# Three stages of a graph-and-attention layer: fp32 products against sums of one-pass products

## The chip, the cores and the metric

One core of a Trainium2 chip runs the whole kernel. The metric is device microseconds (us) from launch to end, as the median of several runs; lower is better. PE is the matrix engine (TensorE), DVE the VectorE, ACT the ScalarE, POOL the GpSimd engine, SP the engine that issues most transfers.

## What is computed

The input is 3125 node rows of 256 numbers and 50,000 weighted edges sorted by destination. Cut to what matters:

```python
xn = layernorm(x)
agg = segment_sum(edge_weight[:, None] * xn[src], dst)       # 50,000 edges
gnn = xn @ w_self.T + agg @ w_neigh.T;  gnn /= max(norm(gnn), eps)
Q, K, v = elu(xn @ Wq) + 1, elu(xn @ Wk) + 1, xn @ Wv         # 8 heads of 32
msg = (Q @ (K.T @ v)) / (Q @ K.sum(0))                        # per head
msg = layernorm(msg @ Wm) * g1 + b1
h = relu(concat([xn, msg]) @ W1) @ W2                         # W1 is 512 x 512
x = x + gnn + xn + layernorm(h) * g2 + b2
y = layernorm(x)
gates = softmax(relu(y @ rw1 + rb1) @ rw2 + rb2) -> best 2 of 6, softmax of them
out = x + sum over 6 experts of gate * (three 256 x 256 layers on y)
```

All of it is held to fp32 quality.

## The kernel before

There are 25 tiles of 125 rows, in 5 groups of 5, and later 7 slabs (four of 4 tiles, three of 3). Every engine runs through one list of steps, `ORDER`, made when the kernel is built: `planned()` yields the steps, `with_quads()` adds up the costs in `COST` and `cost()` and puts a step G (one quad, 512 edges) in wherever the sum says that the quad's gathered rows should have landed. There are 98 quads. Letters of steps:

- D(n): transpose tile n of the normalised rows on PE, ACT copies it into `xnT`. K(n): keys and values of the tile, `xnT` by `wkv_sb` (512 columns) on PE; ACT makes exponential, relu and values from it; DVE's `key(n)` joins them in `rowB`. V(n): K.T @ v on PE. z, w: DVE adds 1280 elements wide to `resid`.
- Per group g: Q, A, T, M (queries, attention, transpose, Wm), S (DVE's norm of the message), N (transpose and gain into `colD`), H(g, 0 to 7) (the first W1 layer: four steps for the first three tiles, 375 columns, and four for the last two, 250 columns; each has a half on `xnT` and a half on `colD`), P (W2), R (DVE's last norm and the sum into `resid`).
- Per slab s: J (graph part), L (DVE), X (transpose), r and l (router), s and e (DVE's and ACT's pieces of softmax and choice of two experts), g (gates transposed), E(s, expert, layer, half), o (DVE's low part of a hidden layer), Y (third layer, added to `resid` by DVE).

POOL gathers: four indirect transfers for a quad, in a ring of four quads; so it can be at most four quads ahead of PE. Between them it splits the 18 expert matrices into a high part (`ew_hl`, type fp32r) and a low part. `SPLIT_AFTER` says after which quad POOL may wait for an expert's matrices, and two are split per quad. A step G on PE is the quad's sums (L853) and then `place_sums` of the quad before it (L746), which waits until DVE has added the window before that one to `accT`.

`product()` (L738) multiplies two operands that are each held as high and low part: high by high, high by low, low by high, each a product of type fp32r. Experts and router use it. K, Q, H, P and J are plain fp32 products; the trace shows each of them as two matmul records.

The first stage: SP loads x; DVE takes means and variances (L1083, L1086), ACT, POOL and DVE normalise (L957, L643, L1096), SP writes the rows for the gathers. Then DVE copies two edge lists out of PSUM (L1126), reads a flag and builds the one-hot rows of two quads (L1168 to L1174), before it enters `ORDER`. PE waits for the edge lists and the flag ahead of K(2) (`start_of_edges`).

## Time and profile before

| | |
|---|---|
| median of 3 runs | 883.12 us (879.43 to 884.18) |
| profiled execution | 883.56 us, span of its instructions 881.5 us |
| share of the span in which PE is busy | 90% |
| mean granted TensorE clock | 0.98 of full speed |
| moved | 76.69 MB, mean 87 GB/s |

The span is the time from the first to the last instruction; 2.06 us of the execution lie outside it. A matmul's shown duration includes its way through the array, so the rate of a row of matmuls is read from the distance between starts, not from durations.

### The profile page before, as it was taken

The page shows a single profiled execution, that of the slowest core. Times are in us where ns is not written, and L with a number is a line of the kernel's source. Part 1 is how long each engine was busy: PE and PEld are TensorE (multiplying, and loading weights), DVE is VectorE, ACT ScalarE, POOL GpSimd, SP SyncE. Part 2 cuts the span into 40 slices and gives each one's busy share as a digit, 9 for nine tenths or more (in the row PEclk, how much of TensorE's full clock was granted, in tenths as well). Part 3 has the DMA queues.
Part 4 walks back from the last instruction along what each step waited for, and adds up shares of the span by engine and source line. Part 5 has one row for each costly group of instructions (what it writes and reads, how often), then busy time and mean ns, then how long its engine had stood idle before and what let it go on. Part 6 is the DMA issues. An engine that isn't in the chain of part 4 may idle for free.

```text
span 881.5 us, 14192 instructions
## 1 busy us (share of the span) xinstructions
PE 794.2 (90%) x4652; PEld 606.4 (69%) x4652; DVE 527.0 (60%) x1780; ACT 382.9 (43%) x881; POOL 444.9 (50%) x455
## 2 busy tenths in 40 slices
...
GB/s 223 234 79 171 232 92 63 93 87 105 106 100 98 97 108 107 73 155 99 86 91 78 125 102 97 103 143 93 93 1 41 1 3 39 2 18 1 8 12 17
DMA packets 41083, 76.69 MB, mean 87 GB/s; under 512 B 8291, under 2 KB 26383, under 8 KB 41012
## 3 DMA queue, kind: packets, MB, share of 16 engines
...
## 4 chain that ended last, share of the span: by engine, by line
PE 72%; DVE 18%; issue 4%; ACT 3%; DMA 1%; POOL 1%; DVEq 0%; ACTq 0%; SPq 0%
PE ps_big L738 12%; PE ps_row L738 12%; PE ps_big L836 10%; PE ps_agg L746 6%; PE ps_agg L853 6%; PE ps_big L771 5%; PE ps_row L843 4%; DVE h_hl L1392 4%; PE ps_tr L870 2%; PE ps_row L817 2%; PE ps_att L870 2%; PE ps_big L792 2%; PE ps_agg L738 2%; PE ps_att L801 2%; PE ps_row L781 1%
## 5 line engine op out<-in xcount | busy, mean ns | idle before, releaser
L668 POOL DMA_INDIRECT msg<-xn_rows,srcT x392 | 391.9, 1000 | 161.4 <-issue 109.3
L738 PE MATMUL ps_row<-ew_hl,h_hl 128*125 128x256 f32 x900 | 123.3, 290 | 20.2 <-DVE h_hl L1392 19.4
L1392 DVE TENSOR_TENSOR h_hl<-h_whole,h_hl 128x500 fp32r<-128x500 f32 (+1 forms) x168 | 101.5, 629 | 61.5 <-ACT h_whole L1049 49.6
L738 PEld LDWEIGHTS ps_row<-ew_hl,h_hl 128*125 128x125 f32 x900 | 113.9, 188 | 32.4 <-issue 27.8
L1048 ACT ACTIVATE h_hl<-ps_big,eb_sb 128x500 fp32r<-128x500 f32 (+1 forms) x146 | 93.8, 643 | 83.6 <-PE ps_big L738 78.4
L738 PE MATMUL ps_big<-h_hl,ew_hl 128*128 128x500 f32 (+1 forms) x504 | 112.6, 372 | 4.6 <-DVE h_hl L1392 4.6
L738 PEld LDWEIGHTS ps_big<-h_hl,ew_hl 128*128 128x128 f32 x504 | 89.4, 188 | 16.8 <-issue 7.1
L1049 ACT ACTIVATE h_whole<-ps_big,eb_sb 128x500 f32<-128x500 f32 (+1 forms) x146 | 92.9, 636 | 0.0
L1400 DVE SCALAR_TENSOR_TENSOR resid<-ps_row,gates_all,resid 125x256 f32<-125x256 f32 x150 | 72.2, 482 | 29.1 <-PE ps_row L738 25.6
L738 PE MATMUL ps_big<-x_hl,ew_hl 128*128 128x500 f32 (+1 forms) x372 | 89.3, 388 | 0.3
L1017 ACT COPY sums<-ps_agg 128x256 f32<-128x256 f32 x98 | 36.6, 373 | 114.3 <-PE ps_agg L746 114.2
L746 PEld LDWEIGHTS ps_agg<-spread_hot,sums 128*128 128x128 f32 x392 | 51.5, 191 | 46.5 <-issue 46.5
L1189 DVE TENSOR_TENSOR accT<-accT,ps_agg 128x128 f32 x98 | 28.0, 285 | 89.9 <-PE ps_agg L746 85.6
L738 PEld LDWEIGHTS ps_big<-x_hl,ew_hl 128*128 128x128 f32 x372 | 67.0, 191 | 14.0 <-ACT h_whole L1049 3.3
L746 PE MATMUL ps_agg<-spread_hot,sums 128*128 128x64 f32 x392 | 64.8, 288 | 6.0 <-DVE accT L1189 6.0
L853 PE MATMUL ps_agg<-msg,onehot 128*32 128x256 f32 x784 | 63.1, 393 | 5.2 <-DMA msg<-xn_rows,srcT 4.7
L771 PE MATMUL ps_big<-wkv_sb,xnT 128*125 128x512 f32 x100 | 50.6, 630 | 9.0 <-issue 9.0
L836 PE MATMUL ps_big<-xnT,w_sb 128*128 128x375 f32 (+1 forms) x160 | 51.0, 442 | 7.1 <-ACT colD L999 7.1
L836 PE MATMUL ps_big<-colD,w_sb 128*128 128x375 f32 (+1 forms) x160 | 49.9, 434 | 0.0
L1005 ACT ACTIVATE hid<-ps_big 128x375 f32<-128x375 f32 (+1 forms) x40 | 17.3, 432 | 72.6 <-PE ps_big L836 72.6
L843 PE MATMUL ps_row<-w_sb,hid 128*125 128x256 f32 x200 | 47.3, 380 | 0.0
L836 PEld LDWEIGHTS ps_big<-xnT,w_sb 128*128 128x128 f32 x160 | 29.5, 195 | 16.4 <-issue 9.4
...
## 6 DMA issues: line engine op xcount, KB each, us to landing
msg<-xn_rows,srcT POOLq DMA_INDIRECT x392, 2.8
...
```

The source lines that it names most:

```text
L668: nc.gpsimd.indirect_dma_start(out=msg[:, place, :], out_offset=None, in_=xn_dram[:, :], in_offset=bass.IndirectOffsetOnAxis(ap=srcT[:, q ...
L738: last = nc.tensor.matmul(out, w, x, start=(k == 0), stop=(k == len(steps) - 1))
L746: last = nc.tensor.matmul(ps_agg[:, 1, k * WIN:(k + 1) * WIN], sums[:, k * 128:(k + 1) * 128], spread_hot[:, q % RQ, :], start=True, stop= ...
L771: last = nc.tensor.matmul(bank[0:TR, :], xnT[:, c, n * TR:(n + 1) * TR], wkv_sb[:, c, :], start=(c == 0), stop=(c == KC - 1))
L836: last = nc.tensor.matmul(bank[:, 0:n * TR], w1_sb[:, c, m * 128:(m + 1) * 128], col, start=(c == 0), stop=(c == 2 * KC - 1))
L843: last = nc.tensor.matmul(bank[0:TR, 0:D], hid[:, c, k * TR:(k + 1) * TR], w2_sb[:, c, :], start=(c == 0), stop=(c == H1 - 1))
L853: last = nc.tensor.matmul(ps_agg[HOT * c:HOT * (c + 1), 0, 0:D], onehot[:, q % RQ, c, :], msg[:, (q % RQ) * QC + c, :], start=True, stop=True)
L1017: nc.scalar.copy(sums[:, :], ps_agg[:, 0, 0:D]).then_inc(s_part, 1)
L1048: nc.scalar.activation(hi[:, 0, m, 0:w], bank[:, 0:w], ACT.Relu, bias=bias)
L1049: nc.scalar.activation(whole[:, 1, m, 0:w], bank[:, 0:w], ACT.Relu, bias=bias).then_inc(s_ev["E"], 1)
L1392: nc.vector.tensor_tensor(out=hl[:, 1, m, 0:w], in0=whole[:, 1, m, 0:w], in1=hl[:, 0, m, 0:w].bitcast(F32), op=ALU.subtract).then_inc(lo, 1)
L1400: nc.vector.scalar_tensor_tensor(out=resid[:, n, :], in0=bank[0:TR, 0:D], scalar=gates_all[:, n, e:e + 1], in1=resid[:, n, :], op0=ALU.mul ...
```

## The change

1. K: `wkv` is split into `wkv_hi` (ACT) and `wkv_lo` (POOL, between its normalised tiles 9 and 10), and each transposed tile into two parts in `xk_hl`, two tiles deep: ACT copies the high part and then `xnT`, DVE subtracts (`low_columns`). K is now six one-pass products of 512 columns in place of two fp32 products. ACT's copies for tile n wait until K(n-2) has read its place.
2. H: W1's half on `xnT` is split (step c) and the group's columns are split into `xg_hl` (step x): ACT copies, DVE subtracts, 376 and 250 columns in two chunks each. The half on `xnT` is six one-pass products per step in place of two fp32 products; the half on `colD` stays. SP loads that half of W1 only when all of K has been done. Steps c and x(0) stand right behind S(0), x(g+1) behind N(g+1, 0).
3. The copies of the two edge lists go from DVE to ACT, ahead of its first normalised tiles; PE's wait for the flag goes from K(2) to K(4).
4. Of slab 0's softmax, s1, s2, e1 and s3 go from in front of the first expert to behind its first and second layer.
5. SP loads `xn_slab` for slab 1 right before the matrices of expert 2, no longer ahead of all.
6. Costs in the planner: K from 1.73 to 1.45, H from 2.54 and 1.71 to 2.35 and 1.6. So quads move: the last quad ahead of P(4, 4) is G52 where it was G55, and fewer quads stand in front of each later stage (6 in place of 8 ahead of K(24), 48 for 51 ahead of J(0, 0), 54 for 58 ahead of E(0, 0)).

```diff
-    COST = {"D": 0.22, "K": 1.73, "V": 0.45, "A": 0.46, "T": 0.23, "M": 0.88, "N": 0.3, "P": 1.75, "G": 1.08, "J": 1.76,
+    COST = {"D": 0.22, "K": 1.45, "V": 0.45, "A": 0.46, "T": 0.23, "M": 0.88, "N": 0.3, "P": 1.75, "G": 1.08, "J": 1.76,
...
+        yield ("c", 0)
+        yield ("x", 0)
...
-                          "P0 * P1 * N0 P2 N1 P3 * N2 P4 N3 N4 R", g + 1, g)
+                          "P0 * P1 * N0 x P2 N1 P3 * N2 P4 N3 N4 R", g + 1, g)
...
+        first = {(0, 0): "s1 s2", (0, 1): "e1 s3 g"}
...
+        EARLY, EARLY_LOW = 2, 4
...
+        GROUP_PARTS = ((0, PARTS[0][1] * TR + 1, 0), (PARTS[1][0] * TR, PARTS[1][1] * TR, 1))
...
             sp.wait_ge(s_xnT_out, 16 * NG)
-            sp.wait_ge(s_lists, 1)
+            sp.wait_ge(s_mm["K"], NT)
+            sp.dma_start(w1x_raw[:, :, :], chunked(w1)[:, 0:KC, :]).then_inc(s_w1x, 16)
+            sp.wait_ge(s_lists, 2)
             sp.wait_ge(s_go, 1)
-            load_slab(1)
...
                     sp.wait_ge(s_mm["H"], COUNT["H"])
+                    if b == 2:
+                        load_slab(1)
...
+                    if n == EARLY * TG:
+                        pool.wait_ge(s_wkv_hi, 1)
+                        nc.gpsimd.tensor_tensor(out=wkv_lo[:, :, :], in0=wkv_raw[:, :, :], in1=wkv_hi[:, :, :].bitcast(F32),
+                                                op=ALU.subtract).then_inc(s_wkv_lo, 1)
...
-                    for c in range(KC):
-                        last = nc.tensor.matmul(bank[0:TR, :], xnT[:, c, n * TR:(n + 1) * TR], wkv_sb[:, c, :],
-                                                start=(c == 0), stop=(c == KC - 1))
-                    last.then_inc(s_mm["K"], 1)
+                    pe.wait_ge(s_xhl, n + 1)
+                    product(bank[0:TR, :], [([xk_hl[:, n % 2, k, c, :] for k in range(2)], [wkv_hi[:, c, :], wkv_lo[:, c, :]])
+                                            for c in range(KC)]).then_inc(s_mm["K"], 1)
...
+                    pe.wait_ge(s_w1x_lo, 1)
+                    pe.wait_ge(s_xg, len(PARTS) * (g + 1))
+                    first, wide, pad = GROUP_PARTS[k // H1]
+                    mine = slice(m * 128, (m + 1) * 128)
+                    product(bank[:, 0:wide],
+                            [([w1x_hi[:, c, mine], w1x_lo[:, c, mine]],
+                              [xg_hl[:, part, c, first + pad:first + pad + wide] for part in range(2)]) for c in range(KC)],
+                            more=True)
...
+            act.wait_ge(s_edge_tr, 3)
+            for t, bank in ((relT, ps_row[0:ER, 1, 0:NCH]), (wT, ps_agg[0:ER, 1, 0:NCH])):
+                nc.scalar.copy(t[:, :].rearrange("p (q j) -> p j q", j=QC), bank.rearrange("p (j q) -> p j q", j=QC)
+                               ).then_inc(s_lists, 1)
...
+            act.wait_ge(s_wkv, 32)
+            nc.scalar.copy(wkv_hi[:, :, :], wkv_raw[:, :, :]).then_inc(s_wkv_hi, 1)
...
                     n = step[1]
+                    if n >= 2:
+                        act.wait_ge(s_mm["K"], n - 1)
+                    nc.scalar.copy(xk_hl[:, n % 2, 0, :, :], cols(bank[:, 0:KC * TR]))
...
+            def low_columns(n):
+
+                read(dve, ("D", n))
+                nc.vector.tensor_tensor(out=xk_hl[:, n % 2, 1, :, :], in0=xnT[:, :, n * TR:(n + 1) * TR],
+                                        in1=xk_hl[:, n % 2, 0, :, :].bitcast(F32), op=ALU.subtract).then_inc(s_xhl, 1)
```

**Order on DVE in the keys-and-values stage.** `rowB` is `key(n)`, `resid` a step z. Before:

```order
L1105 SCALAR_TENSOR_TENSOR rowB<-el_e,el_r 125x256 x2
L1223 TENSOR_TENSOR resid<-resid,rowA 125x1280
L1105 SCALAR_TENSOR_TENSOR rowB<-el_e,el_r 125x256 x2
L1223 TENSOR_TENSOR resid<-resid,rowC 125x1280
L1105 SCALAR_TENSOR_TENSOR rowB<-el_e,el_r 125x256 x2
```

After, where `xk_hl` is the subtraction of `low_columns`:

```order
L1133 TENSOR_TENSOR xk_hl<-xnT,xk_hl 128x250
L1166 SCALAR_TENSOR_TENSOR rowB<-el_e,el_r 125x256
L1133 TENSOR_TENSOR xk_hl<-xnT,xk_hl 128x250
L1166 SCALAR_TENSOR_TENSOR rowB<-el_e,el_r 125x256
L1280 TENSOR_TENSOR resid<-resid,rowA 125x1280
L1133 TENSOR_TENSOR xk_hl<-xnT,xk_hl 128x250
L1166 SCALAR_TENSOR_TENSOR rowB<-el_e,el_r 125x256
L1133 TENSOR_TENSOR xk_hl<-xnT,xk_hl 128x250
L1166 SCALAR_TENSOR_TENSOR rowB<-el_e,el_r 125x256
L1280 TENSOR_TENSOR resid<-resid,rowC 125x1280
```

Each tile's `key` now has a subtraction ahead of it.

**Order on DVE behind S(0).** The first row is the end of S(0), `colB` belongs to Q of group 1, `onehot` to a quad. Before:

```order
L1281 TENSOR_SCALAR rowA<-rowA,mv_g,rs_g 125x256 x5
L1258 SCALAR_TENSOR_TENSOR colB<-el_e,el_r 128x375 x2
L1258 SCALAR_TENSOR_TENSOR colB<-el_e,el_r 128x250
L1168 TENSOR_TENSOR onehot<-win_iota,relT 128x128
L1171 TENSOR_SCALAR spread_hot<-win_iota,off_all 128x64
L1174 TENSOR_TENSOR onehot<-onehot,wT 128x128
```

After:

```order
L1352 TENSOR_SCALAR rowA<-rowA,mv_g,rs_g 125x256 x5
L1306 TENSOR_TENSOR w1x_lo<-w1x_raw,w1x_hi 128x1024
L1313 TENSOR_TENSOR xg_hl<-xnT,xg_hl 128x2x376
L1313 TENSOR_TENSOR xg_hl<-xnT,xg_hl 128x2x250
L1329 SCALAR_TENSOR_TENSOR colB<-el_e,el_r 128x375 x2
L1329 SCALAR_TENSOR_TENSOR colB<-el_e,el_r 128x250
L1225 TENSOR_TENSOR onehot<-win_iota,relT 128x128
L1228 TENSOR_SCALAR spread_hot<-win_iota,off_all 128x64
L1231 TENSOR_TENSOR onehot<-onehot,wT 128x128
```

Three subtractions, of 1024, 752 and 500 elements, now stand between the norm and Q's rows.

**Order on PE around the end of group 4 and the start of slab 0.** L843 is P(4, 4), L891 the router, L853 and L746 a quad, L738 E(0, 0, 0), L870 J of slab 1. Before:

```order
L843 MATMUL ps_row<-w_sb,hid 125x256 x4
L891 MATMUL ps_tr<-rw_sb,rhid 125x6 x4
L853 MATMUL ps_agg<-msg,onehot 32x256 x4
L746 MATMUL ps_agg<-spread_hot,sums 128x64 x2
L853 MATMUL ps_agg<-msg,onehot 32x256 x4
L746 MATMUL ps_agg<-spread_hot,sums 128x64 x2
L738 MATMUL ps_big<-x_hl,ew_hl 128x500 x12
L853 MATMUL ps_agg<-msg,onehot 32x256 x4
L746 MATMUL ps_agg<-spread_hot,sums 128x64 x2
L870 MATMUL ps_att<-ws_sb,xn_slab 125x256 x2
L870 MATMUL ps_att<-wn_sb,accT 125x256 x2
L870 MATMUL ps_tr<-ws_sb,xn_slab 125x256 x2
```

After (L870, L918, L880 with L769, L760, L897):

```order
L880 MATMUL ps_agg<-msg,onehot 32x256 x4
L769 MATMUL ps_agg<-spread_hot,sums 128x64 x2
L870 MATMUL ps_row<-w_sb,hid 125x256 x4
L918 MATMUL ps_tr<-rw_sb,rhid 125x6 x4
L880 MATMUL ps_agg<-msg,onehot 32x256 x4
L769 MATMUL ps_agg<-spread_hot,sums 128x64 x2
L760 MATMUL ps_big<-x_hl,ew_hl 128x500 x12
L880 MATMUL ps_agg<-msg,onehot 32x256 x4
L769 MATMUL ps_agg<-spread_hot,sums 128x64 x2
L897 MATMUL ps_att<-ws_sb,xn_slab 125x256 x2
L897 MATMUL ps_att<-wn_sb,accT 125x256 x2
```

One quad has gone from between the router and the expert to a place ahead of P(4, 4), and so ahead of R on DVE.

## Rows read from the trace of the kernel before

**Rows 1.** the page, busy time, share and instructions of each engine

```profile
PE 794.2 (90%) x4652; PEld 606.4 (69%) x4652; DVE 527.0 (60%) x1780; ACT 382.9 (43%) x881; POOL 444.9 (50%) x455
```

**Rows 2.** timeline of PE in the keys-and-values stage: start us, us, what, idle before

```profile
43.70 1.88 PE L771 MATMUL ps_big<-wkv_sb,xnT 128*125 128x512 f32 x4
...
45.41 0.61 PE L781 MATMUL ps_row<-v_g,rowB 125*128 125x129 f32 x4
...
46.08 1.88 PE L771 MATMUL ps_big<-wkv_sb,xnT 128*125 128x512 f32 x4
```

**Rows 3.** timeline of ACT and of DVE in the same stage

```profile
45.61 0.38 ACT L976 ACTIVATE el_e<-ps_big 125x256 f32<-125x256 f32 x1 [1.18 <-PE ps_big L771]
...
48.96 0.42 DVE L1105 SCALAR_TENSOR_TENSOR rowB<-el_e,el_r 125x256 f32<-125x256 f32 x1 [1.96 <-ACT v_g L978]
```

**Rows 4.** timeline of PE where one-pass products already run (slabs 1 and 6)

```profile
470.34 2.98 PE L738 MATMUL ps_big<-x_hl,ew_hl 128*128 128x500 f32 x12
...
473.15 3.12 PE L738 MATMUL ps_row<-ew_hl,h_hl 128*125 128x256 f32 x24
...
821.55 2.30 PE L738 MATMUL ps_agg<-x_hl,ew_hl 128*128 128x376 f32 x12
...
823.69 2.42 PE L738 MATMUL ps_row<-ew_hl,h_hl 128*125 128x256 f32 x18
```

**Rows 5.** timeline of ACT and DVE in the first 40 us

```profile
19.49 1.56 ACT L957 ACTIVATE rowC<-resid,rtmp_all,rstd_all 125x256 f32<-125x256 f32 x3
...
21.24 0.45 DVE L1086 BATCH_NORM_AGGREGATE mv_all<-st_all 125x2 f32<-125x6 f32 x5
...
26.56 4.72 DVE L1096 TENSOR_SCALAR xn_rows<-resid,mv_all,rstd_all 125x256 f32<-125x256 f32 x11
...
34.08 0.85 DVE L1126 COPY wT<-ps_agg 128x392 f32<-128x392 f32 x1
...
37.33 0.28 DVE L1174 TENSOR_TENSOR onehot<-onehot,wT 128x128 f32<-128x128 f32 x1
```

**Rows 6.** timeline of POOL and DVE at 331 us

```profile
331.17 1.28 POOL L685 TENSOR_TENSOR ew_hl<-ew_raw,ew_hl 128x512 fp32r<-128x512 f32 x1
...
331.35 1.11 DVE L68 TENSOR_TENSOR rt_g<-rs_g 125x5 f32<-125x5 f32 x1
```

**Rows 7.** timeline of PE in one step H of three tiles

```profile
350.67 1.42 PE L836 MATMUL ps_big<-xnT,w_sb 128*128 128x375 f32 x4
...
351.93 1.42 PE L836 MATMUL ps_big<-colD,w_sb 128*128 128x375 f32 x4
```

**Rows 8.** timeline of DVE, ACT and PE: a long operation, then group 0

```profile
49.31 1.48 DVE L1223 TENSOR_TENSOR resid<-resid,rowC 125x1280 f32<-125x1280 f32 x1
...
130.03 0.38 ACT L984 ACTIVATE el_e<-ps_big 128x250 f32<-128x250 f32 x1 [2.32 <-DVE colB L1258]
...
135.24 2.84 PE L836 MATMUL ps_big<-xnT,w_sb 128*128 128x375 f32 x4 [0.98 <-ACT colD L999]
```

**Rows 9.** timeline of PE around the start of slab 0

```profile
393.21 1.08 PE L853 MATMUL ps_agg<-msg,onehot 128*32 128x256 f32 x8 [3.50 <-DMA msg<-xn_rows,srcT]
...
400.01 1.09 PE L746 MATMUL ps_agg<-spread_hot,sums 128*128 128x64 f32 x4 [5.72 <-DVE accT L1189]
...
400.86 4.11 PE L738 MATMUL ps_big<-x_hl,ew_hl 128*128 128x500 f32 x12
...
411.08 2.97 PE L738 MATMUL ps_big<-h_hl,ew_hl 128*128 128x500 f32 x12 [1.11 <-DVE h_hl L1392]
...
435.66 3.20 PE L738 MATMUL ps_row<-ew_hl,h_hl 128*125 128x256 f32 x24 [3.18 <-DVE h_hl L1392]
```

**Rows 10.** timeline of POOL, last gather of quad 57 and of quad 60

```profile
390.30 0.95 POOL L668 DMA_INDIRECT msg<-xn_rows,srcT  x1 [0.30 <-issue]
...
418.06 0.95 POOL L668 DMA_INDIRECT msg<-xn_rows,srcT  x1 [0.30 <-issue]
```

**Rows 11.** the waits of POOL: us in total, times, longest us

```profile
POOL msg L668 <- PE ps_agg L853: 45.7, 26, 7.7
```

More of the change, by code:

```diff
@@ L130, in cost @@
         if kind == "H":
-            return 2.54 if step[2] < H1 else 1.71
+            return 2.35 if step[2] < H1 else 1.6
         if kind in "rE":
@@ L199, in planned @@
                             yield from slab_step(token, s + 1)
-                    for token in own.get((e, at), "").split():
-                        if not (s == 0 and token[0] == "s"):
-                            yield from slab_step(token, s)
+                    for token in (first if s == 0 and e == 0 else own).get((e, at), "").split():
+                        yield from slab_step(token, s)
         for m in range(KC):
```

83 lines of the change are left out of this document (59 added, 24 removed).

## The prediction

> **What bounds the kernel now.** The page comes first: PE is busy for 90% of the span, the next engine for 60% [rows 1], so a microsecond taken from PE's stream is worth about one, and a wait that the change puts into that stream costs one. The timeline of PE says at what rate. In the keys-and-values stage K(4) starts at 43.70, V(2) behind it at 45.41 and K(5) at 46.08: K takes 1.71, V and D 0.67, a tile 2.38 us, back to back [rows 2]. Next the two engines that feed it: ACT has stood idle for 1.18 us ahead of a tile's first operation, DVE for 1.96 ahead of `key` [rows 3]. This stage is PE's alone. The rest of the reading is of places where PE does wait: the start, the step from S to H in group 0, and the start of slab 0; they come with the terms below.
>
> **Term 1, K.** One-pass products of this kind run already: twelve of 500 columns take 473.15 - 470.34 = 2.81 us, 0.234 each, and twelve of 376 columns 823.69 - 821.55 = 2.14, 0.178 each [rows 4]. The first is 0.026 over 500 columns at 2.4 GHz (0.208), so 512 columns take 0.239 and K's six 1.44. That saves 0.27 us a tile against 1.71. New beside it: ACT copies once more per tile, which costs it at most the 0.38 of a shown operation and it had 1.18 free; DVE subtracts 250 columns, taken as the 0.42 of `key`, twice per two tiles, out of 1.96 free ahead of every second `key` [rows 3]. From the end of K(n) to K(n+2) the new loop holds two copies and a subtraction, some 1.3 us with their signals, while PE has K(n+1), two V and two D to do, 2.8 us. So I take the work as hidden. If the loop or a DVE sum z is not hidden, up to the whole 0.27 per tile is lost. K(4) to K(24): 21 x 0.27 = **5.7 us gained**.
>
> The Trainium skill ("TensorE: Matmul & The Clock Gate", section "Back-to-back issue gap") gives 131 ns as the sustained distance of matmuls of 512 columns with their weight loads. By it K would be 0.79 us and not 1.44. The row shows 0.234 at 500 columns for this type and kernel, so the sum goes by the row.
>
> **Term 2, the start.** DVE ends its normalised tiles at 26.56 + 4.72 = 31.28, copies two lists until 34.93, and ends the one-hot rows at 37.61; behind that it will make the low part for K(4) [rows 5]. The copies leave it: 1.5 us less (two of 0.85 that overlap). But four subtractions stand ahead of or among the tiles (1.7 us), and the first waits: ACT is done with its tiles at 19.49 + 1.56 = 21.05, copies 1024 columns of `wkv` (1.1, an estimate from 0.38 for 256), then POOL subtracts 1024. POOL took 1.28 for 512 columns, and a tiny DVE operation that started behind it at 331.35 lasted until 332.46, that is until POOL was done at 332.45 [rows 6]. So 2.4 us of POOL, from 22.2 to 24.6, hold DVE, which is free at 21.24 + 0.45 = 21.69 [rows 5]: 2.9 us of wait. The low part for K(4) is then due at 37.61 - 1.5 + 1.7 + 2.9 + 0.4 = 41.1, against a K(4) at 43.70 now [rows 2]: 2.6 earlier. PE will have stood before it, and a block of twelve products that started behind a wait shows 4.11 us in place of 2.98 [rows 4, 9]; I take 1.1 off: **1.5 us gained**. Bounds: if POOL doesn't hold DVE, 3.1; if the flag and K(3) come late too, a loss of 2. The first gather starts some 4 us later, but G0 stands as late as before.
>
> **Term 3, H.** The half on `xnT` takes 351.93 - 350.67 = 1.26 us in a step of 375 columns [rows 7]; six products of 376 columns take 6 x 0.178 = 1.07. At 250 columns it is 0.84 by columns, against 6 x 0.13 = 0.78. A group saves 4 x 0.19 + 4 x 0.06 = 1.0, five groups **5.0 us**. Step x costs ACT about 1.4 us and DVE 626 x 2 elements at the 1.48 us for 1280 [rows 8], 1.5. For groups 1 to 4 it lies among P's products (1.9 us each on PE, with one copy of ACT and one operation of DVE), so I count nothing; if that cover is gone it costs 2.9 a group.
>
> **Term 4, steps c and x(0).** Here there is no cover. DVE goes from S straight to Q's rows, and ACT already waits 2.32 us for them at 130.03; the gains into `colD` stand behind that on ACT, and H(0, 0) at 135.24 waits for them [rows 8]. Now 1024 + 1252 elements are subtracted first: 2276/1280 x 1.48 = 2.6 us, with two more signals **3.0 us lost**, once. ACT's own part (2.5 us) fits into its wait. Bounds: 0, were DVE early, and 5, were W1's load late.
>
> **Term 5, slab 0.** Before E(0, 0), PE waits twice: 3.50 for the gather of quad 57, and 5.72 because the place of that quad needs a sum that DVE makes only behind R; E starts at 400.86 and its second layer at 411.08, after another 1.11 for DVE [rows 9]. In the new order the sum stands ahead of R, and o ahead of the softmax, so the last two waits should go. What is late next is the gather. POOL splits two matrices after each of these quads; from the last gather of quad 57 (390.30) to that of quad 60 (418.06) it needs 27.8 us, 9.25 a quad [rows 10]. The pattern of splits is the same after the change, at G53 for G57. Count from the landing of that quad (393.21) as zero, and put it 1.5 later, since the load for slab 1 now stands ahead of expert 2's. Landings: 1.5, 10.8, 20.0, 29.3, 38.5. E(0, 0) starts at 2.7 and ends at 6; G54 waits until 10.8; with J its second layer starts at 15.5 (17.9 before). But G56 and G57 now both stand in the first Y, where G60 alone stood: PE would be there at 32, the rows at 38.5. Third layer of expert 1: 38.5 + 1.1 + two layers of 2.9 + 0.7 = 46.1, and one quad more is done than before (1.1): 45.0 against 42.45 (435.66, with a wait of 3.18 for DVE) [rows 9]. **2.6 us lost.** If the rows aren't late, the 4 us at E's second layer stay gained and this term is at least +4 instead.
>
> **Sum.** 5.7 + 1.5 + 5.0 - 3.0 - 2.6 = 6.6. The profiled execution took 883.56 us, 0.44 over the median of the runs shown: 883.56 - 6.6 = **877 us**. The moved quads cost nothing by themselves, as each is only done later. Its own range is 871 to 882.
>
> **Rivals.**
> - *The gather is in time in slab 0.* For it: R no longer stands ahead of the sum, and POOL has 45.7 us of waits for PE over the run [rows 11]. Against: those lie earlier, and POOL is held by the matrices here. 877 - 6.6 = 870.5.
> - *The keys loop binds.* ACT, DVE and PE pass each tile around, and z (1.48 us) can stand ahead of a low part [rows 8]. The period then stays at 2.38 and term 1 is gone: 882.7.
> - *Step x is on the path of every group* (the other side). H(g+1, 0) waits for both low parts, and N's copies on ACT stand behind x. If P's products don't cover them, groups 1 to 4 cost 2.9 each: 877 + 11.6 = 888.6. It decides from 1.6 us a group on. Against: ACT and DVE are less than half and 60% busy [rows 1].
> - *Sustained distance of 131 ns.* PE would outrun ACT, whose five operations need about 1.6 us a tile. K then saves 0.5 more on 21 tiles, and H some 16 us more: 850.
> - *The products are no faster with these operands* (six weight loads of their own per K): terms 1 and 3 are gone, 887.7. Rows 4 are such products with a weight load each, which speaks against it.
>
> The fourth is the rule of the Trainium skill named under term 1; the trace so far contradicts it.
>
> **How the numbers follow.** Chances: forecast 0.50, gather in time 0.17, keys loop 0.14, step x 0.06, 131 ns 0.01, products no faster 0.02, and 0.10 for mixtures on both sides. A measurement here tells 0.5% (4.4 us) from nothing. Faster by more than that is below 878.7: two thirds of the forecast's own range, all of the first rival, half of the mixtures: 0.58. Within 0.5%: the rest of the forecast, the keys loop: 0.34. Slower: step x and the tails: 0.08. The range takes in the first two rivals and leaves out step x: 868 to 885.
>
> **What would show it.** K's starts 2.1 us apart, with PE idle below 0.1 ahead of each; 2.38 would speak for the second rival. K(4) between 40 and 42. H's `xg_hl` half in 1.07 us. DVE's three long subtractions behind S(0), and H(0, 0) some 3 us later than the rest of the stream. Around E(0, 0): no wait for `accT`, waits for `msg` of 3 to 7 us at G54 and G57. The forecast is wrong if the gathers of slab 0 aren't late, or if ACT's `colD` holds PE in every group by over 1.5 us more than now.

## The result, and the profile after

| | before | after |
|---|---|---|
| median of 4 runs, us | 883.65 (879.43 to 884.53) | 872.55 (870.67 to 873.80) |
| ratio to before, 95% interval | | 0.9881 (0.9849 to 0.9912) |
| profiled execution; its span | 883.56; 881.5 | 873.80; 872.0 |

The change makes the kernel 1.2% faster. The forecast was 877 us; the kernel takes 4.5 us less than that and lies inside the range of 868 to 885. The page of the changed kernel, busy time of each engine, answers to [rows 1]:

```profile
PE 781.5 (90%) x4782; PEld 622.9 (71%) x4782; DVE 541.4 (62%) x1814; ACT 398.7 (46%) x920; POOL 447.9 (51%) x456
```

PE is busy for 12.7 us less with 130 matmuls more, and the span is 9.5 us shorter: PE's waits have grown by 3.2 us. The keys-and-values stage on PE, K(5), V(3) and K(6), answers to [rows 2]; the fourth row is of ACT. In brackets stands how long the engine was idle before a row, and what ended it:

```profile
44.78 0.48 PE L760 MATMUL ps_big<-wkv_hi,xk_hl 128*125 128x512 f32 x1
...
46.26 0.61 PE L802 MATMUL ps_row<-v_g,rowB 125*128 125x129 f32 x4
...
46.84 0.48 PE L760 MATMUL ps_big<-wkv_hi,xk_hl 128*125 128x512 f32 x1
```

```profile
48.57 0.37 ACT L1002 CAST xk_hl<-ps_tr 128x250 fp32r<-128x250 f32 x1 [0.57 <-PE ps_big L760]
```

K takes 1.48 us, and a tile 2.06 where it took 2.38. ACT still stands idle for 0.57 us a tile, so the loop is PE's, and the rival of the keys loop is out. (The Trainium skill's 131 ns for a matmul of 512 columns, "TensorE: Matmul & The Clock Gate", section "Back-to-back issue gap", doesn't show here: the starts of these six are 0.23 to 0.32 us apart, 0.25 on average.)

The start, timeline of POOL, DVE and PE, answers to [rows 5] and [rows 6]:

```profile
22.42 2.34 POOL L662 TENSOR_TENSOR wkv_lo<-wkv_raw,wkv_hi 128x1024 fp32r<-128x1024 f32 x1 [0.86 <-ACT wkv_hi L991]
```

```profile
22.90 2.14 DVE L1133 TENSOR_TENSOR xk_hl<-xnT,xk_hl 128x250 fp32r<-128x250 f32 x1 [0.86 <-ACT xnT L1003]
```

```profile
41.27 0.79 PE L760 MATMUL ps_big<-wkv_hi,xk_hl 128*125 128x512 f32 x1 [2.46 <-DVE xk_hl L1133]
```

DVE's first subtraction of 250 columns takes 2.14 us, where the later ones take 0.38 to 0.45, and ends at 25.04, 0.28 behind POOL's. By the Trainium skill ("SBUF — State Buffer", section "Who interferes with whom") an operation of DVE with two inputs in SBUF waits out a GpSimd operation that reads there; the two rows agree with it. K(4) starts at 41.27 (forecast 41.1). It runs at a granted clock of 0.50 (from 41 to 44 us), the 1.2 GHz level, and so takes 2.72 us where K(5) takes 1.48.

Group 0, DVE's last operation ahead of the queries' rows and PE, answers to [rows 8]:

```profile
119.80 1.52 DVE L1313 TENSOR_TENSOR xg_hl<-xnT,xg_hl 128x752 fp32r<-128x752 f32 x2
```

```profile
124.07 0.68 PE L845 MATMUL ps_tr<-ident,rowA 125*128 125x125 f32 x2 [3.69 <-ACT colD L1035]
...
127.37 0.97 PE L760 MATMUL ps_big<-xg_hl,w1x_hi 128*128 128x376 f32 x2 [1.05 <-issue]
```

A step H of 375 columns, as in [rows 7]: the six one-pass products take 332.46 - 331.36 = 1.10 us, where 1.07 was forecast.

```profile
331.36 0.58 PE L760 MATMUL ps_big<-xg_hl,w1x_hi 128*128 128x376 f32 x2 [1.58 <-issue]
...
332.46 1.42 PE L863 MATMUL ps_big<-colD,w_sb 128*128 128x375 f32 x4
```

The start of slab 0 on PE, and what g(0) waited for, answers to [rows 9]:

```profile
375.41 1.03 PE L880 MATMUL ps_agg<-msg,onehot 128*32 128x256 f32 x8 [3.97 <-DMA msg<-xn_rows,srcT]
...
377.24 3.72 PE L760 MATMUL ps_big<-x_hl,ew_hl 128*128 128x500 f32 x12
385.19 0.64 PE L880 MATMUL ps_agg<-msg,onehot 128*32 128x256 f32 x8 [4.22 <-DMA msg<-xn_rows,srcT]
391.23 3.08 PE L760 MATMUL ps_big<-h_hl,ew_hl 128*128 128x500 f32 x12
...
404.96 0.99 PE L925 MATMUL ps_att<-ident,gate_pad 125*18 125x125 f32 x4 [6.00 <-DVEq L1457]
...
422.29 3.19 PE L760 MATMUL ps_row<-ew_hl,h_hl 128*125 128x256 f32 x24 [0.92 <-DVE h_hl L1463]
```

```profile
400.01 0.69 DVE L1442 TENSOR_SCALAR sv<-sv 125x4 f32<-125x4 f32 x1 [4.12 <-ACT sv L1089]
...
401.46 1.24 DVE L1446 TENSOR_TENSOR sm<-sm,sv 125x24 f32<-125x24 f32 x1
```

The wait of 5.72 for `accT` is gone, as forecast, and of the 3.18 for `h_hl` 0.92 are left. The gathers make PE wait at G53 and G54. New is the wait of g(0), the gates of slab 0: step s3 on DVE needed e1, which stood in ACT's queue behind the copies of J(1, 2) and J(1, 3), and then its small operations were slow beside POOL's splits (1.24 us for one of 24 columns, where the same form takes 0.18 at 388 us).

### The profile page after: what moved, and what is told of

It is laid out like the page before. It is cut to its first block, busy times and chain, and to the rows that moved or that the text cites. A ratio compares the mean times of both kernels' runs of the same rounds, so it can differ in the third digit from the quotient of the medians.

```text
span 872.0 us, 14592 instructions
## 1 busy us (share of the span) xinstructions
PE 781.5 (90%) x4782; PEld 622.9 (71%) x4782; DVE 541.4 (62%) x1814; ACT 398.7 (46%) x920; POOL 447.9 (51%) x456
## 4 chain that ended last, share of the span: by engine, by line
PE 70%; DVE 17%; issue 5%; ACT 3%; DMA 2%; POOL 2%; DVEq 0%; SPq 0%; ACTq 0%
PE ps_big L760 21%; PE ps_row L760 12%; PE ps_agg L769 6%; PE ps_agg L880 6%; PE ps_big L863 5%; DVE h_hl L1463 4%; PE ps_row L870 3%; PE ps_tr L897 3%; PE ps_att L897 3%; PE ps_row L838 2%; PE ps_big L813 2%; PE ps_agg L760 2%; PE ps_att L822 2%; POOL msg L690 1%; DMA ew_raw<-in_ew 1%
## 5 line engine op out<-in xcount | busy, mean ns | idle before, releaser
L760 PE MATMUL ps_row<-ew_hl,h_hl 128*125 128x256 f32 x900 | 123.1, 290 | 17.7 <-DVE h_hl L1463 17.7
L760 PEld LDWEIGHTS ps_row<-ew_hl,h_hl 128*125 128x125 f32 x900 | 113.9, 188 | 29.6 <-issue 26.0
L760 PE MATMUL ps_big<-h_hl,ew_hl 128*128 128x500 f32 (+1 forms) x504 | 112.5, 372 | 3.4 <-DVE h_hl L1463 3.4
L760 PEld LDWEIGHTS ps_big<-h_hl,ew_hl 128*128 128x128 f32 x504 | 89.5, 188 | 15.4 <-issue 5.5
L760 PE MATMUL ps_big<-x_hl,ew_hl 128*128 128x500 f32 (+1 forms) x372 | 90.8, 393 | 0.3
L769 PEld LDWEIGHTS ps_agg<-spread_hot,sums 128*128 128x128 f32 x392 | 51.9, 192 | 40.8 <-issue 40.8
L760 PEld LDWEIGHTS ps_big<-x_hl,ew_hl 128*128 128x128 f32 x372 | 68.2, 194 | 13.9 <-ACT h_whole L1099 2.7
L880 PE MATMUL ps_agg<-msg,onehot 128*32 128x256 f32 x784 | 63.0, 393 | 9.0 <-DMA msg<-xn_rows,srcT 9.0
L769 PE MATMUL ps_agg<-spread_hot,sums 128*128 128x64 f32 x392 | 65.3, 290 | 0.4 <-DVE accT L1246 0.4
L760 PE MATMUL ps_big<-xg_hl,w1x_hi 128*128 128x376 f32 (+1 forms) x160 | 42.6, 354 | 7.4 <-issue 7.4
L870 PE MATMUL ps_row<-w_sb,hid 128*125 128x256 f32 x200 | 47.4, 380 | 0.0
L760 PE MATMUL ps_big<-wkv_hi,xk_hl 128*125 128x512 f32 x100 | 40.2, 444 | 5.0 <-DVE xk_hl L1133 5.0
L880 PEld LDWEIGHTS ps_agg<-msg,onehot 128*32 128x32 f32 x784 | 15.5, 108 | 37.0 <-issue 29.9
```

Source lines behind the costliest of these rows:

```text
L760: last = nc.tensor.matmul(out, w, x, start=(k == 0), stop=(k == len(steps) - 1 and not more))
L769: last = nc.tensor.matmul(ps_agg[:, 1, k * WIN:(k + 1) * WIN], sums[:, k * 128:(k + 1) * 128], spread_hot[:, q % RQ, :], start=True, stop= ...
L870: last = nc.tensor.matmul(bank[0:TR, 0:D], hid[:, c, k * TR:(k + 1) * TR], w2_sb[:, c, :], start=(c == 0), stop=(c == H1 - 1))
L880: last = nc.tensor.matmul(ps_agg[HOT * c:HOT * (c + 1), 0, 0:D], onehot[:, q % RQ, c, :], msg[:, (q % RQ) * QC + c, :], start=True, stop=True)
```

## The experiments

All times are medians; the gain is (1 - ratio) x 883.65, with 95% intervals of the ratio. Each ratio is taken to runs of the kernel before that were made beside it (their medians are 882.4 to 884.3), so that gains and medians of different runs can disagree by 1 us or more.

| run | edit to the changed kernel, in short | us | ratio (interval) | gain over before |
|---|---|---|---|---|
| after | none | 872.55 | 0.9881 (0.9849, 0.9912) | 10.5 |
| k_plain | K plain | 872.80 | 0.9883 (0.9850, 0.9917) | 10.3 |
| lists_back | K plain, lists on DVE | 877.69 | 0.9937 (0.9922, 0.9952) | 5.6 |
| h_plain | H plain, no c and x | 876.73 | 0.9926 (0.9901, 0.9951) | 6.5 |
| h_inter | order within H | 871.50 | 0.9865 (0.9850, 0.9880) | 11.9 |
| costs_back | planner's old costs | 880.10 | 0.9969 (0.9949, 0.9989) | 2.7 |
| softmax_back | old softmax order | 870.29 | 0.9863 (0.9841, 0.9884) | 12.1 |
| e1_early | e1 a slot sooner | 870.01 | 0.9860 (0.9832, 0.9888) | 12.4 |
| cx_moved | c, x(0) ahead of A | 875.57 | 0.9930 (0.9904, 0.9956) | 6.2 |
| cx_split | DVE's part behind Q | 868.37 | 0.9820 (0.9806, 0.9833) | 15.9 |
| k_hybrid | K(0) to K(5) plain | 867.49 | 0.9832 (0.9807, 0.9857) | 14.8 |
| best | the last one, cx_split, e1_early | 861.22 | 0.9758 (0.9733, 0.9783) | 21.4 |
| lists_only | before, with lists on ACT | 875.22 | 0.9904 (0.9879, 0.9928) | 8.5 |

**K as before (k_plain).**

```diff
-                    product(bank[0:TR, :], [([xk_hl[...]], [wkv_hi[:, c, :], wkv_lo[:, c, :]]) for c in range(KC)])
+                    for c in range(KC):
+                        last = nc.tensor.matmul(bank[0:TR, :], xnT[:, c, n * TR:(n + 1) * TR], wkv_raw[:, c, :],
+                                                start=(c == 0), stop=(c == KC - 1))
```

> The changed kernel with the K steps as before (two plain fp32 products a tile from wk and wv as loaded), no high and low parts of the weights or of xnT in that stage, and so no long subtraction of POOL at 22 us; all other steps, the places of the quads and ScalarE's edge lists stay as changed. Theory A, the terms as forecast: 5.7 us in the 21 tiles after K(4) and 1.5 us in the start come back: 872.6 + 7.2 = 879.8, K starts 2.38 us apart, POOL's lock of DVE (2.14 us for low_columns(0)) is gone. Rival, the pace of the stage is set by ACT and DVE rather than by PE's products: K starts stay near 2.1 us apart and the time stays within 1 us of 872.6 plus the start's 1.5.

Timeline of PE, the tiles K(4) and K(5) of this run:

```profile
36.66 1.88 PE L790 MATMUL ps_big<-wkv_raw,xnT 128*125 128x512 f32 x4
...
39.04 1.88 PE L790 MATMUL ps_big<-wkv_raw,xnT 128*125 128x512 f32 x4
```

K(5) starts at 39.04 and not at 44.78: between these two traces the high and low parts cost 5.7 us before they have saved anything. Then they save 0.32 us on each of 19 tiles, 6.1 us. The time is the same with and without them. One trace is not exact here: among eight traces of kernels whose K stage begins as in the changed kernel, K(5) starts between 42.71 and 44.85. In the three early ones (softmax_back, e1_early, cx_split) the granted clock is 1.00 from 41 to 44 us and 0.66 to 0.69 in the five before, which hold PE's waits; in the changed kernel it is 1.00 and then 0.50. So up to 2 of the 5.7 us depend on whether the low clock falls on K(4) or on waits. Theory A had the 5.7 us of the tiles right and the start wrong by its sign: without the parts, the start is faster and not slower by 1.5.

**The lists on DVE again (lists_back).**

```diff
-            act.wait_ge(s_edge_tr, 3)
-            for t, bank in ((relT, ps_row[0:ER, 1, 0:NCH]), (wT, ps_agg[0:ER, 1, 0:NCH])):
-                nc.scalar.copy(...).then_inc(s_lists, 1)
...
+            for t, bank in ((relT, ps_row[0:ER, 1, 0:NCH]), (wT, ps_agg[0:ER, 1, 0:NCH])):
+                p.add(nc.vector.tensor_copy(...))
+            p.wait()
+            dve.sem_inc(s_lists, 2)
```

> As the run with all K steps plain (872.8 us), and with the two edge lists copied out of PSUM by VectorE again, behind its key(1), instead of by ScalarE. The H steps, the softmax and the order stay as changed. Theory A, the lists are what gave the start of that run its 7 us (K(4) at 36.7 us instead of 43.7 before): with them back K(4) begins at 41 us or later and the time is 877 to 880. Rival, the start's gain has another cause (the start of the gathers ahead of K(4) instead of K(2)): K(4) stays near 37 and the time within 1 us of 872.8.

```profile
35.74 1.20 PE L800 MATMUL ps_row<-v_g,rowB 125*128 125x129 f32 x4 [5.11 <-DVEq L1175]
...
43.81 1.88 PE L790 MATMUL ps_big<-wkv_raw,xnT 128*125 128x512 f32 x4
```

V(0) waits on PE for both lists, and as DVE's work they come behind eleven normalised tiles and `key(1)`. K(5) stands at 43.81, 4.8 us later than with the lists on ACT; the time is 4.9 us longer. Against the kernel before (K(5) at 46.08, [rows 2]) 2.3 us are left. The move of `start_of_edges` from K(2) to K(4) is the one edit left in this part of PE's order: K(2) now runs at 28.75, ahead of the wait, where it stood behind it. No run has that move alone.

**H as before, no c and x (h_plain).**

```diff
-                    product(bank[:, 0:wide], [...], more=True)
-                    for c in range(KC):
-                        last = nc.tensor.matmul(bank[:, 0:n * TR], w1_sb[:, KC + c, mine], colD[...], start=False, ...)
+                    for c in range(2 * KC):
+                        col = (xnT[...] if c < KC else colD[...])
+                        last = nc.tensor.matmul(bank[:, 0:n * TR], w1_sb[:, c, m * 128:(m + 1) * 128], col, ...)
```

> The changed kernel with the H steps as before (four plain fp32 products a step, w1 whole in one load, no high and low parts of xnT and w1, steps c and x gone); the order of all other steps and the places of the quads are those of the changed kernel. Theory A, the terms as forecast: the stretch from H(0,0) to P(4,0) on PE grows by the forecast's 5.0 us, and H(0,0) starts 3.0 us earlier since c and x(0) are gone. Theory B, a plain fp32 product followed by a one-pass one gives over about 0.19 us sooner than a plain one followed by a plain one, which the forecast left out: the stretch grows by about 8.2 us (0.19 us x 40 steps = 7.6 at most, less what the hi and lo steps cost on other waits). c and x(0) by the trace of the changed kernel: H(0,0) starts 1.5 to 2 us earlier. Sum: A 872.6 + 2.0 = 874.6, B 872.6 + 6.4 = 879.0.

```profile
124.32 2.84 PE L854 MATMUL ps_big<-xnT,w_sb 128*128 128x375 f32 x4 [0.98 <-ACT colD L1026]
...
360.59 3.62 PE L861 MATMUL ps_row<-w_sb,hid 128*125 128x256 f32 x16
```

From H(0, 0) to P(4, 0) it is 360.59 - 124.32 = 236.3 us against 357.27 - 127.37 = 229.9: the parts save 6.4 us in H, between the 5.0 of theory A and the 8.2 of B. H(0, 0) starts 3.05 us sooner, of which 0.2 are there already at the steps Q: c and x(0) cost 2.8, so the forecast's 3.0 stands, and the 1.5 to 2 read from the trace of the changed kernel falls.

**Is the handover between kinds of product a gain? (h_inter)**

```diff
-                    product(... both halves of D ..., more=True)
-                    for c in range(KC):
-                        last = nc.tensor.matmul(..., colD[:, c, ...], ...)
+                    for c in range(KC):
+                        for i, (u, v) in enumerate(((0, 0), (0, 1), (1, 0))):
+                            nc.tensor.matmul(bank[:, 0:wide], (w1x_hi, w1x_lo)[u][:, c, mine], xg_hl[:, v, c, ...], ...)
+                        last = nc.tensor.matmul(..., colD[:, c, ...], ...)
```

> The changed kernel with the products of each H step in another order: the three one-pass products of the first half of D, the plain fp32 product of its colD half, then the same for the second half, where the changed kernel has six one-pass products and then two plain ones. The number and shapes of the products are the same. In the changed kernel a plain product that a one-pass one follows hands over about 0.19 us sooner than one that a plain one follows (0.66 us instead of 0.85 for two products of 250 columns), and a one-pass product ahead of a plain one costs nothing more. Theory A, this is so at every such handover: there is one more in each of the 40 H steps, and the stretch from H(0,0) to P(4,0) (229.9 us) is 7.6 us shorter, but an extra handover back may cost something: 865 to 868 in all. Rival, the 0.19 us belongs to the wait and bank change between steps and not to the kinds: the stretch stays within 1 us of 229.9 and the time of 872.6.

```profile
331.90 0.79 PE L863 MATMUL ps_big<-colD,w_sb 128*128 128x375 f32 x2
332.25 0.80 PE L860 MATMUL ps_big<-xg_hl,w1x_hi 128*128 128x376 f32 x2
332.88 0.33 PE L860 MATMUL ps_big<-xg_hl,w1x_lo 128*128 128x376 f32 x1
```

H(0, 0) to P(4, 0) is 357.27 - 127.44 = 229.8 us, as in the changed kernel. The plain product hands over early (0.35 us, where the one ahead of another plain product takes 0.63, 333.05 to 333.68), but the next two one-pass products take 0.63 instead of the 0.35 that they take in the changed kernel (331.94 to 332.29): 0.28 less, 0.28 more. So what I had read as a gain is only where the record puts the border: theory A is false, and rows of single halves can't be subtracted across a change of kind. Whole steps can.

**The planner's old costs (costs_back).**

```diff
-    COST = {"D": 0.22, "K": 1.45, ...
+    COST = {"D": 0.22, "K": 1.73, ...
-            return 2.35 if step[2] < H1 else 1.6
+            return 2.54 if step[2] < H1 else 1.71
```

> The changed kernel with the planner's old costs for K and H, so that the number of quads that PE has taken at each step is that of the kernel before again: 8 instead of 6 at K(24), 13 instead of 11 at H(0,0), 51 instead of 48 at H(4,0), 58 instead of 54 ahead of E(0,0,0). Theory A, where a quad stands doesn't matter so long as its gather has landed, and the gathers' pace leaves none in hand here: with the quads placed as early as before, PE, which is now 7 us sooner at the end of the K stage and 15 us at slab 0, waits for gathers; the waits for messages grow from 9 us and move ahead of E(0,0,0): 872 to 876. Rival: the gathers are in time, PE has less to do behind E(0,0,0), and it is faster: 868 to 871.

```profile
86.42 1.08 PE L880 MATMUL ps_agg<-msg,onehot 128*32 128x256 f32 x8 [4.77 <-DMA msg<-xn_rows,srcT]
...
88.63 0.77 PE L760 MATMUL ps_big<-wkv_hi,xk_hl 128*125 128x512 f32 x1
...
91.33 0.94 PE L802 MATMUL ps_row<-v_g,rowB 125*128 125x129 f32 x4
...
137.04 0.97 PE L760 MATMUL ps_big<-xg_hl,w1x_hi 128*128 128x376 f32 x2 [1.05 <-issue]
...
394.98 1.08 PE L769 MATMUL ps_agg<-spread_hot,sums 128*128 128x64 f32 x4 [4.60 <-DVE accT L1246]
```

Of the runs that undo one edit this one costs most, 7.5 us. With the quads where they stood, PE reaches the sixth at 81.65 us, and its gather lands at 86.4. The wait costs 4.8 us and some more by the clock behind it: it is 0.50 from 86.4 to 92.0 us, the 1.2 GHz level, and the K step there takes 2.70 us (88.63 to 91.33) instead of 1.48. H(0, 0) starts 9.7 us later, of which 2.3 are the two more quads (1.16 us each). Ahead of E(0, 0, 0) the wait for `accT` is back too, 4.6 us. The profiled execution, 883.5, is 3.4 above this kernel's median, so the trace shows somewhat more than the usual loss. Theory A was right on the wait, and put it too cheap and, in part, at the wrong place: 880.1 and not 872 to 876.

**The old softmax order (softmax_back).**

```diff
-        first = {(0, 0): "s1 s2", (0, 1): "e1 s3 g"}
+        first = {(0, 0): "", (0, 1): "g"}
...
-        "... r P4 R l s0 e0 *"
+        "... r P4 R l s0 e0 s1 * s2 e1 s3"
```

> The changed kernel with slab 0's softmax steps s1, s2, e1 and s3 ahead of the first products of slab 0's expert 0, as before, instead of spread behind them. Theory A: PE then waits again, as before, for the accT addition (5.7 us) behind that chain on DVE, on top of its 4.0 us wait for the gather of G53; the wait of 6.0 us of g(0) is gone, so E(0,0,0) starts 3 to 5 us later and g(0) is reached without a wait: 871.5 to 874. Rival, the spread is worth what it moves, since PE waits for the gather of G53 in any case and the chain runs in that time: E(0,0,0) starts at most 1 us later and all the 6.0 us of g(0) are won: 867 to 869.

```profile
374.81 3.95 PE L760 MATMUL ps_big<-x_hl,ew_hl 128*128 128x500 f32 x12
...
399.19 0.59 PE L925 MATMUL ps_att<-ident,gate_pad 125*18 125x125 f32 x4
...
409.05 0.64 PE L880 MATMUL ps_agg<-msg,onehot 128*32 128x256 f32 x8 [2.50 <-DMA msg<-xn_rows,srcT]
...
416.40 3.22 PE L760 MATMUL ps_row<-ew_hl,h_hl 128*125 128x256 f32 x24 [0.39 <-DVE h_hl L1463]
```

Counted from E(0, 0, 0), the third layer of expert 1 comes after 41.6 us, and after 45.05 in the changed kernel (422.29 - 377.24). E itself isn't later (249.5 us behind H(0, 0), against 249.9), since the chain of the softmax runs while PE waits for the gather of G53 anyway; of the wait for `accT`, 1.9 us come back (at 385.10). The rival holds, less what G57 now waits. The intervals of the two times overlap, so the verdict rests on one timeline each: in these two the spread of the softmax gains nothing and costs 3.5 us in slab 0.

**e1 one slot sooner (e1_early).**

```diff
-        first = {(0, 0): "s1 s2", (0, 1): "e1 s3 g"}
+        first = {(0, 0): "s1 s2 e1", (0, 1): "s3 g"}
```

> The changed kernel with slab 0's step e1 (ScalarE's second exponential) issued one slot sooner, behind s1 and s2 instead of behind slab 1's J(1,2) and J(1,3). Theory A: e1 in ACT's queue is what made g(0) wait 6.0 us on PE at 405 us; with it early DVE's s3 loses its wait of 4.1 us and g(0) waits under 1 us. The gathers then set the next limit: POOL's splits and gathers give a quad each 9.1 us from G54's landing at 385.2 on, so G57 lands at about 412.5 while PE now comes to it at 408.4: a wait of about 4 us there, of the 6.0 only 2 are won: 870.5. Rival 1, all 6.0 come through: 866.6. Rival 2, s3's ten small DVE operations are slow because of POOL (1.2 us for each that meets a split) and g waits on all the same: 872.6.

```profile
375.60 4.07 PE L760 MATMUL ps_big<-x_hl,ew_hl 128*128 128x500 f32 x12
...
397.67 0.59 PE L925 MATMUL ps_att<-ident,gate_pad 125*18 125x125 f32 x4
...
410.92 1.08 PE L880 MATMUL ps_agg<-msg,onehot 128*32 128x256 f32 x8 [5.57 <-DMA msg<-xn_rows,srcT]
...
419.82 3.12 PE L760 MATMUL ps_row<-ew_hl,h_hl 128*125 128x256 f32 x24
```

g(0) doesn't wait any more: e1's place was the cause. But of the 6.0 us the gather of G57 takes 5.6 back. From E(0, 0, 0) to the third layer of expert 1 it is 44.2 us (419.82 - 375.60), 0.8 less. Theory A had the mechanism, and the size of the new wait 1.6 too small. The two spans are 4.4 us apart, and the rest lies where the order is the same: 1.6 us are there at E(0, 0, 0) already (K(5) starts 1.7 sooner, at 43.08, see k_plain), and 1.9 come behind the third layer. So of the 2.5 us between the medians only 0.8 are shown to be the edit's.

**Steps c and x(0) elsewhere (cx_moved, cx_split).**

```diff
-        yield from of("* Q2 Q3 * A0 A1 T0 A2 T1 M0 * A3 T2 M1 A4 T3 M2 * T4 M3 M4 * S", 0, None)
-        yield ("c", 0)
-        yield ("x", 0)
+        yield from of("* Q2 Q3 *", 0, None)
+        yield ("c", 0)
+        yield from of("A0 A1 T0 A2 T1 M0 *", 0, None)
+        yield ("x", 0)
+        yield from of("A3 T2 M1 A4 T3 M2 * T4 M3 M4 * S", 0, None)
```

> The changed kernel with step c ahead of A(0,0) and step x(0) ahead of A(3,0), so that both lie among steps in which PE has its own work, instead of right behind S(0). Theory A: c and x(0) are what makes PE wait 3.69 us (2.10 before) for the column form of group 0's neighbours and 0.87 us for the queries' copies; moved, DVE's rsqrt chain and its normalised rows start as before, PE's wait falls to about 2.1 and H(0,0) comes 1.5 to 2.5 us sooner: 870.6. Rival 1: the wait only moves, because DVE's 2.7 us and ACT's 2.4 us now delay A, T and M steps of group 0 by as much: 872.6. Rival 2: the gain at H(0,0) is lost at slab 0, where the gather of G53 is waited for: 872.6 with H(0,0) 2 us sooner.

```profile
114.41 0.71 PE L824 MATMUL ps_att<-kv_bd,colB 128*125 128x132 f32 x4 [2.49 <-DVE rowB L1342]
```

Rival 1, and worse: the subtractions now hold back DVE's divisions for the A steps (this wait of 2.49, and 3.25 instead of 1.51 at 103 us), and S ends later than it did. 3.0 us lost.

In cx_split c and x(0) stay in their places for ScalarE, and VectorE's subtractions are steps of their own, `cl` and `xl`:

```diff
         yield from of("Q0 * Q1 Q2 * Q3", 1, None)
+        yield ("cl", 0)
+        yield ("xl", 0)
         yield from of("* N0 N1 N2 N3 N4", 0, None)
```

> The changed kernel with ScalarE's rounded copies of steps c and x(0) where they are, right behind S(0), but VectorE's two subtractions (2.7 us) behind the steps Q of group 1, so that they no longer stand ahead of the two query products of VectorE which ScalarE and then PE's N steps wait for. With c and x moved further ahead as a whole the kernel took 875.6 us, since both stood in the way of the A and S steps; without them H(0,0) began 3.05 us sooner. Theory A: PE's wait of 3.69 us ahead of N falls to 1 to 2 us, and the subtractions end before the last colD copy that H(0,0) needs anyway: 1.5 to 2.5 us sooner, 870.5. Rival: the subtractions now end after the colD copies and H(0,0) waits for them on PE: 872 to 873.

```profile
120.86 0.43 PE L847 MATMUL ps_tr<-ident,rowA 125*128 125x125 f32 x2 [1.09 <-ACT colD L1037]
...
123.79 0.58 PE L762 MATMUL ps_big<-xg_hl,w1x_hi 128*128 128x376 f32 x2 [1.11 <-DVE xg_hl L1315]
...
169.09 0.58 PE L762 MATMUL ps_big<-xg_hl,w1x_hi 128*128 128x376 f32 x2 [1.59 <-issue]
```

PE's wait for the N steps falls from 3.69 to 1.09 us, and H(0, 0) starts 3.6 us sooner, of which 0.6 are there already at group 1's steps Q (112.57 and 113.17): about all that c and x(0) cost. Theory A, and a little more than its 1.5 to 2.5. Behind H(0, 0) comes a second gain, which neither theory had. From H(0, 0) to H(1, 0), with as many quads, it is 169.09 - 123.79 = 45.30 us here and 175.43 - 127.37 = 48.06 in the changed kernel. There the wait of 3.69 is followed by a granted clock of 0.50 from 124 to 133 us, and the first step H takes 3.96 us (127.37 to 131.33); here the clock is 1.00 from 116 to 134 and that step takes 2.08 (123.79 to 125.87). The kernel before has the low clock there as well (0.50 from 135 to 138). P(4, 0) so comes 6.9 us sooner, of which the waits for the gathers take back 1.5 (G53 waits 5.52 instead of 3.97).

**Parts only from K(6) on (k_hybrid).**

```diff
+                    if n < PLAIN:
+                        for c in range(KC):
+                            last = nc.tensor.matmul(bank[0:TR, :], xnT[...], wkv_raw[:, c, :], ...)
+                        last.then_inc(s_mm["K"], 1)
+                        continue
+                    if n == PLAIN:
+                        pe.wait_ge(s_wkv_lo, 1)
...
+            if n == 3:
+                yield ("k", 0)
```

`PLAIN` is 6; in the new step k ScalarE copies `wkv_hi` and VectorE subtracts `wkv_lo`, which has a place of its own.

> The changed kernel with K(0) to K(5) as plain fp32 products from wk and wv as loaded and only K(6) to K(24) from high and low parts; ScalarE's rounded copy of the weights and the subtraction of the low part (on VectorE, into a place of its own) come behind K(3) instead of ahead of K(0), so POOL's 2.3 us subtraction and its lock are gone. With all K steps plain the kernel took 872.8 us: K(5) began at 39.04 us instead of 44.78, and the 2.38 us a tile instead of 2.06 gave those 5.7 us back by the end of the stage. Theory A, the high and low parts cost nearly all of what they give, and only in the start: here the start is kept (K(5) at about 39) and 18 tiles at 2.06 are kept too, so the end of the stage and the kernel come about 5.4 us sooner: 867.2. Rival 1, the first gathers (first wait for messages, 41.95 in the changed kernel) aren't in time for an earlier PE, and half or more is waited away in the K stage or at slab 0: 869.5 to 872. Rival 2, the copy, the subtraction and the first low parts on an ACT and a DVE that are still catching up delay K(6) by 2 us or more: 869 to 870.

```profile
38.99 1.88 PE L793 MATMUL ps_big<-wkv_raw,xnT 128*125 128x512 f32 x4
...
41.29 0.48 PE L758 MATMUL ps_big<-wkv_hi,xk_hl 128*125 128x512 f32 x1
...
43.34 0.48 PE L758 MATMUL ps_big<-wkv_hi,xk_hl 128*125 128x512 f32 x1
```

867.49 against 867.2 expected. K(5) starts at 38.99, K(6) 2.30 us behind it without a wait, and each tile takes 2.06 from there. Both things are kept: the fast start and the fast tiles.

**The three together (best).**

> Three edits of the changed kernel together, each of which was faster alone: K(0) to K(5) plain and the weights split behind K(3) (867.5 us alone, 5.1 less), the subtractions of c and x(0) behind the steps Q of group 1 (868.4, 4.2 less), and step e1 of slab 0 one slot sooner (870.0, 2.5 less). Theory A, they lie in three stages and don't touch each other: the gains add up to 11.8 us, 860.8. Rival: an earlier PE only waits longer for gathers and experts' weights at slab 0 (the waits for messages there are 9 us already), and 3 us or more of the sum is lost: 864 or more.

861.22 us: theory A, 0.4 from the sum. It beats both kernels, with an interval apart from that of every other run. The waits for messages are 11.2 us in all, 9.0 in the changed kernel. Since the old softmax order turned out better in slab 0 than the sooner e1, a version with that in its place may be faster still; it wasn't run.

**The lists alone, in the kernel before (lists_only).** The edit is the reverse of that of lists_back, in the kernel before, with `elif n == 4` for `elif n == 2` ahead of `start_of_edges()`.

> The kernel before with two edits alone: ScalarE copies the two edge lists out of PSUM instead of VectorE, and PE's waits for them stand ahead of K(4) instead of K(2). Products, splits, softmax, planner costs and the places of the quads are those of before. In the changed kernel with all K steps plain these two made K(5) begin at 39.04 us instead of 46.08, and putting the lists back on VectorE there cost 4.9 us of the time. Theory A, they are worth the same 7.0 us here and nothing takes it back: 883.2 minus 7.0 = 876.2, and they are more than half of what the whole change gives. Rival, the places of the quads, which fit an end of the K stage at 100 us, don't fit a PE that is 7 us sooner: with the old planner costs the changed kernel waited 4.8 us for the sixth gather at 86.4 us and lost 7.5 us in all; the same wait comes here, and 4 us or more are lost again: 880 or more.

```profile
31.73 0.68 PE L781 MATMUL ps_row<-v_g,rowB 125*128 125x129 f32 x4 [1.57 <-DVE rowB L1109]
...
38.25 1.88 PE L771 MATMUL ps_big<-wkv_sb,xnT 128*125 128x512 f32 x4
...
80.52 0.64 PE L853 MATMUL ps_agg<-msg,onehot 128*32 128x256 f32 x8 [1.05 <-DMA msg<-xn_rows,srcT]
```

Two small edits give 8.5 of the 10.5 us: theory A, and a bit more, K(5) being 7.8 us sooner. Part of the 7.8 is clock: the kernel before runs at 0.50 to 0.53 from 31 to 41 us, in and behind its wait of 9.04 us ahead of K(2), and this one at 1.00. The sixth gather is waited for, but for 1.05 us only. PE comes to it at 79.5 us, earlier than in costs_back (81.65); the kernel before comes to it at 87.03, without a wait. Here the gathers begin at 37.3 us and in costs_back at 41.05: the splits at the start had held up the normalised rows, and with them the first gather, and the last transfer of the sixth quad is issued at 73.64 here and at 77.70 there. So the wait of costs_back came from two sides, a PE that is earlier than in the kernel before and, for the larger part, gathers that are late.

## Why the forecast was right, and where its size was off

**Term 1, K: right.** 0.32 us a tile instead of 0.27, up to 1 us more in all, for the reason given under term 3. The work beside it was hidden, as argued.

**Term 2, the start: right as a sum, and only in part for the reasons given.** K(4) came at 41.27 (41.1 forecast) behind a wait of 2.46, K(5) 1.3 us sooner than before (1.5 forecast), and DVE was held by POOL from 22.9 to 25.04. That PE, which had reached K(4) at 43.70, could be there before 41.1 stood on no row; without it the term would have been nothing, and that it held was luck. And the sum hides two large numbers: lists and `start_of_edges` give 7.0 us at K(5) by k_plain (7.8 by lists_only), and the parts take 5.7 (k_plain). I counted the lists as 1.5 us of DVE time; what they did was to stand ahead of V(0) and K(2) in PE's own order, which [rows 5] show only by DVE's side. Terms 1 and 2 together, which I read as a gain by one-pass products, are by the runs a gain by the lists.

**Term 3, H: the term with the wrong size.** 5.0 us were forecast. h_plain gives 6.4; lists_only and costs_back, with quads at the same places, have middle groups of 229.94 - 176.56 = 53.38 and 237.22 - 185.27 = 51.95, so 1.43 a group and 7.1 in five. I took 0.06 for a step of 250 columns: six products of 0.13 for a half of 0.84. In a row of these products the starts are 0.115 to 0.12 us apart at 250 columns (350.15 to 350.61 are four) and 0.17 at 376, where I had 0.13 and 0.178. Whole steps show it, taken from quad to quad: two steps of 250 columns take 356.08 - 352.06 = 4.02 us in h_plain and 353.08 - 349.37 = 3.71 in the changed kernel, 0.155 a step. A step of 375 with its J ahead takes 4.25 (335.71 to 339.96) and 4.01 (333.72 to 337.73), 0.24 instead of 0.19.

**Term 4, c and x(0): right**, 2.8 for 3.0, and cx_split shows that it was avoidable, with the low clock behind the wait, which the term left out and which the kernel before had too.

**Term 5, slab 0: right in kind, other in its items.** From P(4, 0) to the end of PE's work it is 864.61 - 357.27 = 507.3 us against 498.9, with four more quads (4.6): 3.9 lost, 2.6 forecast. PE doesn't wait for `accT`, as said, and for `h_hl` only 0.92; G54 waits 4.22, as said. G53 waits 3.97, which I had put before the count began; G56 and G57 were in time only because PE lost 6.0 us at g(0) first. Without that (e1_early) G57 waits 5.6, as forecast. That e1 stands in ACT's queue behind the copies of J(1, 2) and J(1, 3) was in the new order, and I had not followed that queue.

**The quads "cost nothing by themselves":** true of the sum, since their 1.16 us each are only moved, but I had no reason for the move. costs_back gives it: 7.5 us hang on the costs of K and H.

By places: at H(0, 0) 7.9 us sooner, less 2.3 for two quads, 5.5 (forecast 4.2); to P(4, 0) 10.5 less 2.3, 8.2 (5.0); slab 0 and after, -3.9 (-2.6). Sum 9.8, beside 9.5 of the span. Of the 8.2, 6.4 to 7.1 are H's; 0.4 are a shorter wait for a gather ahead of H(4, 0) (0.76 for 1.17); for the rest I have no run. No rival came true: the gathers weren't in time, the keys loop didn't bind, step x cost nothing in groups 1 to 4 (H(4, 0) waits 1.58, and 1.52 before).
